# Reordered front of an attention and expert kernel: late chunks stored in other slots, bf16 counts, value tiles moved, an early gelu

## The diff under test

Five things are done in the front; attention and experts are left as they are.

1. The input load of the weights to be folded is cut in two, with one semaphore each; the first fold waits for the first part alone.
2. Value tiles 1 and 2 are computed between the turns of chunks 2 and 4, and the later tiles move up by one or two places.
3. The counts, and the 0/1 matrix that sums them, are bf16. POOL makes the bf16 copy of the matrix once.
4. The parts of chunk 6 go to a slot in another tile, the one that holds the index masks before and expert 1's weights after. The parts of chunk 7 go to the slot of the even chunks. Chunk 6 waits for the token matmuls, chunk 7 for the stores of chunk 4, and the load of expert 1 for the stores of both.
5. ACT runs a gelu on one column right after the masks are scaled. Its output is not used.

```diff
+        spent = sb("spent", [P, 1])
-        cnt = sb("cnt", [P, 1])
+        cnt = sb("cnt", [P, 1], BF16)
+        same_b = sb("same_b", [P, P], BF16)
+        parts_late = flat[:, 4096:4096 + 2 * 2 * 3 * CH // 2].bitcast(BF16).rearrange("p (o e r t) -> p o e r t", o=2, e=2, r=3)
+        def parts_of(k):
+            c, o = divmod(k, 2)
+            return parts_late[:, o] if c == NCH - 2 else parts[:, 0 if c == NCH - 1 else c % 2, o]
...
-            sp.dma_start(raw[:, 0:8 * D + 5 * P], folds).then_inc(s["raw_in"], 16)
-            sp.dma_start(col[:, :], cols).then_inc(s["raw_in"], 16)
+            sp.dma_start(raw[:, 0:4 * D], folds[:, 0:4 * D]).then_inc(s["raw_in"], 16)
+            sp.dma_start(raw[:, 4 * D:8 * D + 5 * P], folds[:, 4 * D:]).then_inc(s["raw_more_in"], 16)
+            sp.dma_start(col[:, :], cols).then_inc(s["raw_more_in"], 16)
...
             store_h0(1)
+            sp.wait_ge(s["qk_out2"], 128)
             load_expert(1, 1)
...
+            pool.wait_ge(s["const_in"], 16)
+            nc.gpsimd.tensor_copy(same_b[:, :], same).then_inc(s["same_done"], 1)
...
             def high_parts(k):
-                if c >= 2:
+                if c == NCH - 2:
+                    act.wait_ge(s["tok_ready"], 1)
+                elif c == NCH - 1:
+                    act.wait_ge(s["qk_out0"], 3 * 64)
+                elif c >= 2:
                     act.wait_ge(s[f"qk_out{c % 2}"], c // 2 * 64)
...
                                  scale=part_id).then_inc(s["hi_part_done"], 1)
+            nc.scalar.activation(spent[:, :], held[:, :], ACT.Gelu_apprx_tanh)
...
             def sum_weights():
-                dve.wait_ge(s["raw_in"], 32)
-                nc.vector.tensor_tensor(out=r_sum, in0=r_uq, in1=r_qr, op=ALU.add)
+                dve.wait_ge(s["raw_in"], 16)
+                nc.vector.tensor_tensor(out=r_sum, in0=r_uq, in1=r_qr, op=ALU.add).then_inc(s["summed"], 1)
+                dve.wait_ge(s["raw_more_in"], 32)
...
             def fold():
-                pe.wait_ge(s["raw_in"], 32)
+                pe.wait_ge(s["raw_in"], 16)
                 pe.wait_ge(s["summed"], 1)
                 for bank, down, up in ((4, r_dq, r_sum), (5, r_dkv, r_uk), (6, r_dkv, r_uv)):
+                    if bank == 5:
+                        pe.wait_ge(s["raw_more_in"], 32)
...
             def count(n):
                 pe.wait_ge(s["cnt_ready"], n)
-                mm(PS[:, 2, 0:1], same, cnt[:, :], start=True, stop=True).then_inc(s["cnt_sum"], 1)
+                mm(PS[:, 2, 0:1], same_b[:, :], cnt[:, :], start=True, stop=True).then_inc(s["cnt_sum"], 1)
...
             turn_xn(2)
+            value_tile(1)
             turn_xn(3)
+            value_tile(2)
             turn_xn(4)
             gate_logits(0)
-            value_tile(1)
+            value_tile(3)
             turn_xn(5)
-            value_tile(2)
-            value_tile(3)
+            value_tile(4)
             turn_xn(6)
-            value_tile(4)
+            value_tile(5)
             turn_xn(7)
-            value_tile(5)
+            value_tile(6)
             turn_logits(0)
-            value_tile(6)
             gate_logits(1)
             value_tile(7)
```

More of the change, by code:

```diff
@@ L291, in program @@
         PS = ctx.enter_context(nc.psum_tensor("PS", [P, 8, 512], F32))
-        names = """const_in gate_in raw_in w_in x_in0 x_in1 x_in2 x_in3 x_in4 x_in5 x_in6 x_in7 mv_done rstd_done shift_done xn_low_done xn_high_done scaled base_done
+        names = """const_in gate_in raw_in raw_more_in w_in x_in0 x_in1 x_in2 x_in3 x_in4 x_in5 x_in6 x_in7 mv_done rstd_done shift_done xn_low_done xn_high_done scaled base_done
             turned xnT_done lg_ready lg_done summed folded w_done bias_ready bias_done bo_ready bo_done ones_bv
             acc_out0 acc_out1 tab_out tl_ready tanh_done gate_done st_ready ve_done wtok_done cnt_ready cnt_sum
-            pr_ready hi_done rest_done mid_done v_done parts_done qk_out0 qk_out1 h0_ready h0_done h0_hi h0_rest h0_mid h0_parts h0_out tiles_done res_free
+            pr_ready hi_done rest_done mid_done v_done parts_done qk_out0 qk_out1 qk_out2 h0_ready h0_done h0_hi h0_rest h0_mid h0_parts h0_out same_done tiles_done res_free
             sum_ready sums_done pos_ready pos_turned pos_done oh_done hi_done_oh hi_part_done tok_ready tok_done idx_ready idx_done wcol_out
@@ L389, in store_parts @@
                     sp.dma_start(qk[o, c // 2, :, eo * P + lo:(eo + 1) * P, tsl].rearrange("r p t -> p r t"),
-                                 parts[lo:P, c % 2, o, eo, :, :]).then_inc(s[f"qk_out{c % 2}"], 16)
+                                 parts_of(k)[lo:P, eo, :, :]).then_inc(s[f"qk_out{2 if c >= NCH - 2 else c % 2}"], 16)
             def store_h0(n):
@@ L440, in _ @@
                         for c in range(2):
-                            sp.wait_ge(s[f"qk_out{c}"], 64 * (NCH // 2))
+                            sp.wait_ge(s[f"qk_out{c}"], 64 * (NCH // 2 - 1))
+                        sp.wait_ge(s["qk_out2"], 128)
                         sp.wait_ge(s["h0_out"], 256)
@@ L504, in third_parts @@
                 pool.wait_ge(s["mid_done"], k + 1)
-                nc.gpsimd.tensor_tensor(out=parts[:, c % 2, o, :, 2, :], in0=rest[:, c % 2, o, :, :], in1=parts[:, c % 2, o, :, 1, :],
+                nc.gpsimd.tensor_tensor(out=parts_of(k)[:, :, 2, :], in0=rest[:, c % 2, o, :, :], in1=parts_of(k)[:, :, 1, :],
                                         op=ALU.subtract).then_inc(s["parts_done"], 1)
@@ L583, in _ @@
                     for c in range(2):
-                        pool.wait_ge(s[f"qk_out{c}"], 64 * (NCH // 2))
+                        pool.wait_ge(s[f"qk_out{c}"], 64 * (NCH // 2 - 1))
+                    pool.wait_ge(s["qk_out2"], 128)
                     pool.wait_ge(s["base_done"], NCH)
@@ L661, in high_parts @@
                 act.wait_ge(s["bias_done"], 1)
-                if c >= 2:
+                if c == NCH - 2:
[3 more added lines that the diff above has]
+                elif c >= 2:
                     act.wait_ge(s[f"qk_out{c % 2}"], c // 2 * 64)
                 for eo in range(2):
-                    last = nc.scalar.activation(parts[:, c % 2, o, eo, 0, :], PS[:, third_bank(k) + eo, :], ACT.Identity, bias=(b_q, b_k)[o][eo])
+                    last = nc.scalar.activation(parts_of(k)[:, eo, 0, :], PS[:, third_bank(k) + eo, :], ACT.Identity, bias=(b_q, b_k)[o][eo])
                 last.then_inc(s["hi_done"], 1)
@@ L670, in middle_parts @@
                 act.wait_ge(s["rest_done"], k + 1)
-                nc.scalar.activation(parts[:, c % 2, o, :, 1, :], rest[:, c % 2, o, :, :], ACT.Copy).then_inc(s["mid_done"], 1)
+                nc.scalar.activation(parts_of(k)[:, :, 1, :], rest[:, c % 2, o, :, :], ACT.Copy).then_inc(s["mid_done"], 1)
             def values_out(c):
@@ L845, in fold_weights @@
                 dve.wait_ge(s["bias_ready"], 1)
-                dve.wait_ge(s["summed"], 1)
+                dve.wait_ge(s["summed"], 2)
                 nc.vector.tensor_tensor(out=bias[:, :], in0=PS[:, 3, 0:9], in1=col[:, 2:11], op=ALU.add).then_inc(s["bias_done"], 1)
@@ L857, in remainders @@
                     last = nc.vector.scalar_tensor_tensor(out=rest[:, cc, o, eo, :], in0=PS[:, third_bank(k) + eo, :], scalar=(b_q, b_k)[o][eo],
-                                                          in1=parts[:, cc, o, eo, 0, :], op0=ALU.add, op1=ALU.subtract)
+                                                          in1=parts_of(k)[:, eo, 0, :], op0=ALU.add, op1=ALU.subtract)
                 last.then_inc(s["rest_done"], 1)
@@ L1196, in count @@
             def count(n):
+                assert RUN <= 256
+                if n == 1:
+                    pe.wait_ge(s["same_done"], 1)
                 pe.wait_ge(s["cnt_ready"], n)
-                mm(PS[:, 2, 0:1], same, cnt[:, :], start=True, stop=True).then_inc(s["cnt_sum"], 1)
+                mm(PS[:, 2, 0:1], same_b[:, :], cnt[:, :], start=True, stop=True).then_inc(s["cnt_sum"], 1)
             def half_third(h):
```

## The program it belongs to

```python
xn = layernorm(x)                                  # x: 4 x 1024 x 256, f32
# attention: 16 heads of 16, low-rank q, k and v
ct_q, ct_kv = xn @ Wd_q + b, xn @ Wd_kv + b
query = heads(ct_q @ Wu_q + b) + heads(rope(ct_q @ Wq_r + b))
key   = heads(ct_kv @ Wu_k + b) + heads(rope(xn @ Wk_r + b))
value = heads(ct_kv @ Wu_v + b)
attn  = softmax(query @ key.T / scale) @ value @ Wo + b
# experts: each of 8 takes its 512 best tokens of 4096
scores = (tanh(xn @ gate_w.T) + 1) / 2
vals, idx = top_k(scores.T, 512)
y = layernorm(xn[idx]) * gamma + beta
o = (gelu(y @ fc1.T + b1) @ fc2.T + b2) * vals
ffn = xn.at[idx].add(o)
out = x + attn + ffn
```

## Where the time went without the edit

| what | value |
|---|---|
| time, median of 3 | 1166.13 us (1165.76 to 1167.39) |
| profiled execution: its time / its span | 1167.51 us / 1165.4 us |
| PE busy over the span | 1122.4 us (96%) |
| DVE / ACT / POOL busy | 817.3 / 680.9 / 190.7 us |
| PE busy by stretch: 0 to 48.1 (start, up to the first count) | 35.95 us |
| 48.1 to 104.1 (bisection) | 54.81 us |
| 104.1 to 124.4 (ranks and indices) | 20.30 us |
| 124.4 to 153.9 (up to the first expert) | 26.74 us |
| 153.9 to 190.0 (expert 0) | 33.88 us |
| 190.0 to 380.0 (further experts) | 190.00 us |
| PE waits in turns of chunks 3 and 4, each | 1.21 us |
| ACT table load ahead of the first gelu | at 157.78, 1.28 us |
| loads of expert 1's four tensors, issued | 173.51 to 176.35 |
| DMA share from 180 to 184 / from 184 to 188 | 0.43 / 0.00 |

### Its profile

The page is one execution under the profiler, slowest core; times in us unless marked ns, Lnnn a source line. Parts: engine busy times, 40 slices in busy tenths (PEclk is TensorE's granted clock), DMA queues, the critical chain, the costliest instruction groups (busy, mean ns, idle before and its releaser), DMA issues.

```text
span 1165.4 us, 27190 instructions
## 1 busy us (share of the span) xinstructions
PE 1122.4 (96%) x11842; PEld 528.0 (45%) x11842; DVE 817.3 (70%) x1172; ACT 680.9 (58%) x1257; POOL 190.7 (16%) x145
## 2 busy tenths in 40 slices
PE   6999989999999999999999999999999999999998
PEld 5764446666666633333344333334433333433323
DVE  6478744334433788888887888888788888788802
ACT  4664441111111377777765777776677777577794
POOL 2614653344442100010000001000001000000000
PEclk8999999999999999999999999999999999999999
DMA  7735596777441004133031450330505313011001
GB/s 233 187 135 168 167 262 191 164 158 158 123 109 18 11 11 57 28 67 57 8 51 19 75 93 3 56 57 2 74 21 92 44 15 57 2 39 39 3 2 37
DMA packets 69079, 90.04 MB, mean 77 GB/s; under 512 B 9760, under 2 KB 52256, under 8 KB 68832
## 3 DMA queue, kind: packets, MB, share of 16 engines
q1 hardware_dynamic: 61584, 75.38, 29.6%
q0 software_dynamic: 7376, 12.92, 4.9%
HBM read 58.36 MB, written 29.52 MB: 75 GB/s over the span
## 4 chain that ended last, share of the span: by engine, by line
PE 86%; DVE 10%; ACT 2%; DMA 1%; issue 1%; POOL 0%; SPq 0%; DVEq 0%; ACTq 0%
PE PS L1341 36%; PE PS L1470 18%; PE PS L1447 9%; PE PS L1426 9%; DVE marks L1006 5%; PE PS L1229 3%; PE PS L1397 2%; PE PS L1362 2%; PE PS L1211 1%; PE PS L1414 1%; DVE arena L857 1%; PE PS L1137 1%; ACT expP L781 1%; PE PS L1330 1%; PE PS L1366 1%
## 5 line engine op out<-in xcount | busy, mean ns | idle before, releaser
L1006 DVE TENSOR_REDUCE marks<-PS 128x1 f32<-128x1024 f32 x512 | 604.5, 1218 | 159.4 <-PE PS L1414 88.9
L781 ACT ACTIVATE expP<-PS 128x512 f32<-128x512 f32 x1024 | 531.7, 605 | 223.0 <-PE PS L1341 222.8
L1341 PE MATMUL PS<-arena 96*32 96x512 bf16 (+1 forms) x4096 | 292.3, 380 | 9.2 <-DVE marks L1006 7.3
L1341 PE MATMUL PS<-qkbuf 99*32 99x512 bf16 (+1 forms) x3784 | 272.7, 381 | 7.1 <-DVE marks L1006 5.4
L1470 PE MATMUL PS<-expP,Vg 128*17 128x512 f32 x2048 | 265.4, 592 | 1.9 <-ACT arena L765 1.1
L1341 PEld LDWEIGHTS PS<-arena 96*32 96x32 bf16 (+1 forms) x4096 | 103.5, 95 | 209.9 <-issue 53.0
L1341 PEld LDWEIGHTS PS<-qkbuf 99*32 99x32 bf16 (+1 forms) x3784 | 95.4, 95 | 183.4 <-ACT expP L781 39.6
L754 ACT ACTIVATE arena<-PS,arena 128x512 f32<-128x512 f32 x64 | 43.9, 687 | 181.0 <-PE PS L1426 181.0
L1426 PE MATMUL PS<-arena,expP 128*128 128x512 f32 x256 | 119.5, 592 | 2.2 <-ACT arena L754 2.2
L1447 PE MATMUL PS<-expP,arena 128*128 128x256 f32 x512 | 114.9, 379 | 0.0
L541 POOL COPY Vg<-V 128x544 f32<-128x544 f32 x16 | 10.7, 712 | 605.5 <-PE PS L1470 605.5
(11 more groups left out here) (181 smaller groups left out, 687.4 us busy)
## 6 DMA issues: line engine op xcount, KB each, us to landing
expP<-fc SPq DMA_DIRECT2D x16, 1024.0 KB, 7.5
qkbuf<-qk SPq DMA_DIRECT2D x96, 128.0 KB, 6.2
arena<-qk SPq DMA_DIRECT2D x96, 128.0 KB, 5.5
qk<-arena SPq DMA_DIRECT2D x16, 384.0 KB, 3.8
qk<-arena SPq DMA_DIRECT2D x16, 336.0 KB, 3.2
qkbuf<-x SPq DMA_DIRECT2D x8, 512.0 KB, 8.1
table<-qkbuf POOLq DMA_DIRECT2D x8, 512.0 KB, 7.5
acc<-expP SPq DMA_DIRECT2D x8, 512.0 KB, 2.9
```

The costliest lines, as they stand in the source:

```text
L781: nc.scalar.activation(expP[:, p % RING * PAIRS_KT + i // G4, i % G4, :], PS[:, score_bank(g, tile, last), :], ACT.Exp, scale=SCALE).then_ ...
L1006: return nc.vector.tensor_reduce(nmax[:, which, n], PS[:, bank:bank + 2, :].rearrange("p b k -> p (b k)"), AX.X, ALU.max, negate=True)
L1341: ins = mm(PS[part, bank, :], rows[:, at + part.start:at + part.stop], moving, start=True, stop=True)
```

## On the chip

The kernel now needs 0.54% less time.

The kernel after took 1159.25 us (median of 4, 1157.25 to 1160.02), the kernel before 1166.76 us (median of 4). The ratio is 0.9946, with a 95% interval of 0.9926 to 0.9965: 7.5 us faster. 1158.5 us was forecast.

The account below looks back on a forecast made before the run. PE, 96% busy, sets the pace, so only its gaps and work ahead of expert 1 count. Terms of 1.9, 3 and 3.9 us make 8.8, minus 1 given back, about 7.8: 1158.5 us, range 1155.3 to 1162.5.

Parts of the forecast that it names:

- Start: Work up to the gate scores: an earlier first fold and value tiles in PE's gaps, together 1.9 us.
- DVE paces the chunks behind it: Chunks behind the first fold: of about 1.6 us that the fold runs early, perhaps 0.6 us comes through.
- the two value tiles: Turns 3 and 4: tiles of 1.0 us each fill PE's 1.21 us gaps; about 1.3 us comes through.
- Bisection: Counting rounds: one bf16 pass saves about 0.13 us in 11 rounds, 0.2 in every second of 15; sum 3 us.
- Late chunks: Chunks 6 and 7 up to expert 0's third group: it starts 3.9 us earlier than the 4.9 already won.
- the chain behind ACT's wait: Behind ACT's 8.07 us store wait before chunk 6: projection there 3 us earlier, then remainders, row normalisation, head rotation follow.
- PE's gap before the turned rows: Late chunks: PE's 2.76 us gap ahead of the turned rows shrinks by 1.7 us.
- the eight slow matmuls behind it: Behind the gap before the turned rows: slow matmuls recover, from 4.74 us to 3.7.
- Given back by the later load of expert 1's weights: Ahead of expert 1: its load waits for stores taking 10 us to land; 1 us taken off.
- The extra wait on the stores: Expert 1's load; as rival, the saturated queue delays it about 9 us, giving all back: 1166.5 us; same 0.04.

## Review

### Why the prediction was right in the sum and wrong in its terms

**The main cause of the 7.5 us** is the start: the gate scores come 4.73 us earlier (42.94 instead of 47.67 us; 42.52 in a second profiled execution of the changed kernel). That is 60% of the 7.82 us by which the attention starts earlier; the bisection adds 2.47 us, and all that lies between it and the attention 0.62 us. The new order of the value tiles alone, put into the kernel before, brought the scores 2.40 us forward and the kernel from 1165.39 to 1163.19 us. In traces in which PE had lost its full clock ahead of the first turn, the split load is worth the other half: 2.33 us from there to the changed kernel, 1.91 us from the kernel before to the one with split load and old order. Where PE kept its clock through the first turn, it brought nothing: the scores came at 42.37 us with the one load and at 42.52 us with the split one.

That the start counts most is read from these marks. The times of whole kernels don't rank the steps. Taken out of the changed kernel one at a time, by the ratios the split load cost 1.7 to 2.1 us, the order 1.4 to 1.7, the new slots 2.9 to 3.3, the early gelu 2.2 to 2.6 and the bf16 counts 0.7 to 1.0, and each of these figures is open by 2.5 to 3 us to either side.

**Start: forecast 1.9 us, measured 4.73.** The forecast had the first fold, with the smaller load, 1.6 us ahead, and the step that failed is what came next: "DVE paces the chunks behind it, so perhaps 0.6 us comes through". In the profiled executions of the two kernels PE had fallen to half clock by the first turn, and the pace was set by PE and ACT in turn: a turn, ACT's copy of 1.02 us out of the same banks, the next turn. In the kernel before, the idle time ahead of the fifth turn was put down to DVE, but ended just behind an ACT copy at 28.92 us. This loop handed on nearly all of the early start, which was 2.44 us and not 1.6: the first three turns are all 2.44 us earlier, the next two 2.17. DVE's own rows moved by 0.55 us only (17.07 instead of 17.62), which is the 0.6 us forecast. Where PE kept its full clock through the first turn, DVE did set the pace: ACT's normalisation ahead of the fifth turn waited 0.50 us for it in the second profiled execution of the changed kernel and 0.42 us in the kernel with one load. So what the forecast lacked was PE's half clock, which made PE slower than DVE. The 1.3 us forecast for the two value tiles is about right (1.19 us by the run with their old order put back), but the clock was left out of the sum: in that run the scores came 2.82 us later, 1.63 us of it because the fifth turn took 1.79 us instead of 1.06 and the first gate matmuls 2.82 instead of 1.92. With the gaps filled PE kept its full clock there.

**Bisection: forecast 3 us, measured 2.47** (and 2.46 with f32 counts put back, 56.45 us against 53.99). The mechanism was right: one pass for the count instead of two. The rounds shrank from 1.95 to 1.84 us, 0.11 us each where 0.13 was forecast. 0.34 us is lost between bisection and indices. What was not foreseen is that the traces show little of it further on: with f32 counts expert 1 started at 179.46 us, against 178.75 and 179.73 us in the two profiled executions of the changed kernel, and the whole kernel took 1158.44 us against 1158.50 us on the same chip, with an interval of 2 us to either side.

**Late chunks: forecast 3.9 us, measured 1.45** up to expert 0's third group (27.64 us behind the cast of the chosen tokens' indices instead of 29.09; 27.73 to 27.86 us in three more traces with the new slots and the early gelu, 26.69 us in the one with f32 counts put back). The step that failed is the chain behind ACT's wait: ACT's wait of 8.07 us did go, but a new one of 6.22 us came, for the stores of head 0's first half, whose slot is used twice. In the kernel before it did not show, since ACT came there only at 152.00, when those stores had just landed. With a second slot for head 0 the third group came 1.81 us earlier behind the index cast (25.83 us instead of 27.64), though ACT still waited 4.41 us for other stores: the wait was real. Ahead of it, PE's gap before the turned rows was forecast to shrink by 1.7 us and shrank from 2.76 to 2.42; the eight slow matmuls behind it did recover (3.60 us instead of 4.74). So expert 0 began 2.24 us sooner behind the cast, and then its stop ahead of the third group grew from 2.16 to 3.03 us.

The two parts of this term, slots and early gelu, don't add up in the traces. From index cast to expert 1 it took 55.93 and 55.94 us with neither (the kernel before, and the one with the new order alone), 54.89, 56.26, 54.91 and 54.80 us with both (53.52 us with f32 counts put back), 56.83 us with the gelu alone, and 57.65 us with the slots alone. With only one of them PE's idle time gathers in one stop (4.52 us ahead of expert 0, or 4.57 us ahead of its third group), and half clock follows (0.64 on average from 148.4 to 152.7 us; 12.19 us for a group of 10.57). But it is not shown that one part is worth nothing without the other: each of the two stands on one trace, and the 56.26 us are a trace with both in which half clock followed as well (12.26 us for the group).

On ScalarE: Activation LUTs, What ACT_TABLE_LOAD costs, the Trainium skill gives 1283 ns for the load, which the 1.28 us here bear out, and a drain of 1380 ns on top, which they don't: in the kernel without the early gelu ACT's work ended at 150.98 us, the load ran from 151.00, and the gelu started at 152.29.

**Given back by the later load of expert 1's weights: forecast 1 us, measured 0.41** from expert 0's third group to expert 1. The mechanism was right in that the load comes late for PE: the weights of expert 1 land at 178.62 us, and PE, which has stood idle for 0.25 us, takes them at 178.75. In the second profiled execution PE came at 179.73 us and did not wait. The extra wait on the stores, which the forecast named, is not what costs: the queue had issued the stores ahead only at 168.99 us, and the load follows at 169.13. That the throughput of the DMA engines holds up the queue is argued and not shown; their busy share is 1.08 to 1.10 in the windows from 150 to 158 us, at 131 to 133 GB/s. With the second slot for head 0 PE was ready 1.8 us earlier and waited 2.82 us for these weights; the kernel took 1157.90 us against 1158.50. The Trainium skill says (DMA: Bandwidth & Descriptors, Queues, rings and completion order) that each DMA engine consumes the descriptors of a ring in ring order; the trace agrees as far as it goes, as the load, issued at 169.13 us behind the last store at 168.99, landed at 178.62.

So the sum (7.8 us forecast, 7.5 measured) was right by luck: a start forecast 2.8 us too small and a late part forecast 2.5 us too large cancelled.

**What stays open.** How much the split load is worth at the end is known only to the width of the intervals: without it the ratio was 0.9964, with it 0.9946 and 0.9949 on two other occasions. The same holds for the bf16 counts. How often PE keeps its full clock through the first turn, on which the gain of the split load hangs, is not known from ten profiled executions. An earlier place of expert 1's load in the queue was not tried.

### What to carry to other kernels

Before you call an engine the pacer, check which instruction ended just ahead of the wait. With two semaphores the name in the row can be the wrong one, and a loop through two engines hands on an early start only for as long as no third engine is slower. Fill gaps of the matmul engine with work that is due anyway; it counts twice where the gap would have cost the clock. When you take a wait away, look up who waits next on the same engine and on the same queue: here a second use of one slot, and then a full queue, took back much of what the new slots had won.

### What the runs showed of the hardware that was not expected

- The same program lost PE's full clock at different moments. In the first profiled execution of the changed kernel the granted clock was 0.78 from 12 to 14 us and 0.50 from 14 to 16, after PE had run matmuls of one column; in a second profiled execution of it the clock was 0.86 from 14 to 16 and 0.50 from 16. With the kernel before's load and the new order it had fallen by 16 us in one kernel and stayed up to 18 us in another, and the scores came at 45.27 and 42.37 us: 2.9 us for the same work of PE. The Trainium skill states (TensorE: Matmul & The Clock Gate, What's actually happening) that the number of slow matmuls of one kernel varies from run to run; these traces agree.
- Stops of 3.03 and 3.13 us ahead of the same group of matmuls: the clock stayed at 2.4 GHz after the one (10.57 us for 24 matmuls) and fell to 1.2 GHz after the other (12.26 us).
- Hence differences of 1 to 3 us between variants of this kernel are not to be read from one profile; marks have to be compared where the clock fell at the same place.
